# Scaling the layernorm rows on ScalarE instead of VectorE in an eight-core macaron block

### Which function is being tuned?

```python
x = x + 0.5 * ffn(_layernorm(x))
x = x + attention(_layernorm(x))      # causal, 16 heads
x = x + 0.5 * ffn(_layernorm(x))

def _layernorm(x, axis=-1, eps=1e-05):
    m = jnp.mean(x, axis=axis, keepdims=True)
    v = jnp.var(x, axis=axis, keepdims=True)
    return (x - m) / jnp.sqrt(v + eps)

def ffn(h):                           # up 256 -> 1024, down 1024 -> 256
    shared = jnp.square(jax.nn.relu(h @ up_w)) @ down_w
    routed = (h @ expert_w) * (sum of the two largest of h @ gate_w)
    return layernorm_with_gain_and_bias(shared + routed)
```

### What does the change do?

Before, VectorE computes (x - mean) * (1/sd) with one tensor_scalar a tile, 34 tiles in all. After, VectorE computes the reciprocal and one more small operation, shift = -mean/sd, for all tiles of the chunk; ScalarE then computes x * (1/sd) + shift with one Identity activation a tile. The waits for the `xn` buffer (`turned`, `proj_done`) move with it to ScalarE, and VectorE waits for the previous `xn_ready` before it writes the reciprocals anew. ScalarE does this in the event "rows", right behind "root".

```diff
+            def normed(ln, c):
+                act.wait_ge(shift_ready, ln + 1)
+                if ln:
+
+                    act.wait_ge(turned, 2 * ln)
+                if c == OWNC:
+
+                    act.wait_ge(proj_done, OT)
+                for j in range(tiles_of(c)):
+                    last = nc.scalar.activation(xn[:, j], x_tile(c, j), ACT.Identity, bias=shift[:, j:j + 1], scale=rs[:, j:j + 1])
+                last.then_inc(xn_ready, 1)
+
...
+                elif kind == "rows":
+                    normed(LN[tuple(what)], what[1])
...
                 ln = LN[(part, c)]
                 v_.wait_ge(sd_ready, ln + 1)
                 n = tiles_of(c)
+                if ln:
+
+                    v_.wait_ge(xn_ready, ln)
                 link(nc.vector.reciprocal(rs[:, 0:n], sd[:, 0:n]))
-                if ln:
-
-                    v_.wait_ge(turned, 2 * ln)
-                if c == OWNC:
-
-                    v_.wait_ge(proj_done, OT)
-                for j in range(n):
-                    last = nc.vector.tensor_scalar(xn[:, j], x_tile(c, j), mv[:, j, 0:1], rs[:, j:j + 1], ALU.subtract, ALU.mult)
-                last.then_inc(xn_ready, 1)
+                nc.vector.scalar_tensor_tensor(shift[:, 0:n], mv[:, 0:n, 0], -1.0, rs[:, 0:n], ALU.mult, ALU.mult).then_inc(shift_ready, 1)
```

More of the change, by code:

```diff
@@ L325, in build @@
         rs = tiny("rs", [P, TC])
+        shift = tiny("shift", [P, TC])
         stat2 = tiny("stat2", [P, 6])
@@ L400, in build @@
         dve, pool = sem("dve"), sem("pool")
-        stats_done, mv_ready, sd_ready, xn_ready = (sem(n) for n in ("stats_done", "mv_ready", "sd_ready", "xn_ready"))
+        stats_done, mv_ready, sd_ready, shift_ready, xn_ready = (
+            sem(n) for n in ("stats_done", "mv_ready", "sd_ready", "shift_ready", "xn_ready"))
         turned, xT_hi, xT_lo, own_copied = (sem(n) for n in ("turned", "xT_hi", "xT_lo", "own_copied"))
```

### Where does the old version spend its time?

One profiled execution on the slowest core, in us unless ns is written; L12 is line 12 of the kernel. 1 busy time (PEld: TensorE's weight loads), 2 busy tenths in 40 slices (PEclk: granted clock), 3 DMA queues, 4 the chain that ended last, 5 costly groups with the idle time before them and its releaser, 6 DMA issues.

```text
span 333.9 us, 6241 instructions; the slowest of 8 cores (323.6 to 333.9 us)
## 1 busy us (share of the span) xinstructions
PE 261.7 (78%) x2380; PEld 201.6 (60%) x2380; DVE 209.1 (63%) x488; ACT 137.8 (41%) x302; POOL 82.3 (25%) x125
## 2 busy tenths in 40 slices
PE   6596899599986996868899578226397999997594
PEld 6485896489864895546687566113143555554494
DVE  3569789858797675967889740005179687400365
ACT  2375138542285430325112367103043565875251
POOL 2055405752056600325320413000010010100070
PEclk9689699989999997979799899759599999997599
DMA  6930000517715417710004599349200000000000
GB/s 125 306 104 2 1 2 9 126 51 119 103 24 126 118 36 94 100 16 3 0 2 85 145 112 155 92 77 106 37 2 2 1 2 4 2 2 4 0 2 31
DMA packets 23226, 19.44 MB, mean 58 GB/s; under 512 B 6300, under 2 KB 22684, under 8 KB 23196
## 3 DMA queue, kind: packets, MB, share of 16 engines
q1 hardware_dynamic: 23196, 19.04, 30.0%
HBM read 12.85 MB, written 3.80 MB: 50 GB/s over the span
## 4 chain that ended last, share of the span: by engine, by line
PE 39%; DVE 24%; DMA 13%; issue 8%; SPq 6%; ACT 5%; POOL 4%; DVEq 0%; POOLq 0%; ACTq 0%
PE ps L1037 11%; PE ps L1204 7%; SPq L534 6%; PE ps L1101 6%; PE ps L1162 5%; PE ps L1189 5%; DMA K<-k_parts_d 5%; DVE hT L863 5%; DMA q_parts_d<-q_parts 4%; DVE ps L868 2%; POOL sq L631 2%; DVE xn L849 2%; DMA raw_u<-in_up_w 2%; DMA Q<-q_parts_d 1%; DVE wall L815 1%
## 5 line engine op out<-in xcount | busy, mean ns | idle before, releaser
L631 POOL TENSOR_TENSOR sq<-relu 128x512 f32<-128x512 f32 (+1 forms) x40 | 42.6, 1070 | 120.5 <-ACT relu L726 103.9
L784 ACT ACTIVATE pr<-ps 128x512 f32<-128x512 f32 (+3 forms) x96 | 44.8, 474 | 54.7 <-PE ps L1189 52.8
L1037 PE MATMUL ps<-xT,wall 128*128 128x512 f32 (+1 forms) x240 | 61.0, 412 | 6.2 <-DVE xT L856 3.5
L1101 PE MATMUL ps<-wall,hT 128*128 128x256 f32 x384 | 55.2, 296 | 3.7 <-DVE hT L863 3.7
L1037 PEld LDWEIGHTS ps<-xT,wall 128*128 128x128 f32 x240 | 46.0, 213 | 16.0 <-issue 3.7
L1101 PEld LDWEIGHTS ps<-wall,hT 128*128 128x128 f32 x384 | 50.7, 197 | 4.8 <-DVE hT L863 4.4
L868 DVE CUSTOM_DVE_ANT_0 ps<-ps,mask 128x512 f32<-128x512 f32 (+1 forms) x48 | 41.2, 879 | 15.6 <-PE ps L1162 12.0
L863 DVE TENSOR_TENSOR hT<-sq,hT 128x512 fp32r<-128x512 f32 x32 | 31.8, 1004 | 12.9 <-ACT hT L676 7.5
L1162 PE MATMUL ps<-K,Q 128*128 128x512 bf16 x64 | 21.0, 413 | 22.1 <-DMA Q<-q_parts_d 12.2
L1204 PE MATMUL ps<-pr,V 128*17 128x128 f32 (+7 forms) x768 | 33.9, 251 | 1.6 <-ACT sums L795 1.5
L726 ACT ACTIVATE relu<-ps 128x512 f32<-128x512 f32 (+1 forms) x40 | 22.2, 556 | 27.1 <-PE ps L1037 22.8
(11 more groups left out here) (105 smaller groups left out, 369.3 us busy)
## 6 DMA issues: line engine op xcount, KB each, us to landing
k_parts_d<-parts SPq DMA_DIRECT2D x8, 384.0 KB, 3.3
K<-k_parts_d SPq DMA_DIRECT2D x8, 384.0 KB
K<-ones SPq DMA_DIRECT2D x4, 512.0 KB, 5.9
K<-k_parts_d SPq DMA_DIRECT2D x8, 256.0 KB
x<-in_x SPq DMA_DIRECT2D x3, 512.0 KB, 5.4
raw_u<-in_up_w SPq DMA_DIRECT2D x2, 512.0 KB, 7.7
raw_d<-in_down_w SPq DMA_DIRECT2D x1, 1024.0 KB, 9.3
K<-k_parts_d SPq DMA_DIRECT2D x8, 128.0 KB
```

The lines of the kernel that those rows point to most:

```text
L631: nc.gpsimd.tensor_tensor(sq[:, u % 2, 0:width(c)], r, r, ALU.mult).then_inc(sq_done, 1)
L784: nc.scalar.activation(pr[:, e % NPR, :, q0:P], ps[:, bank_of(event), :].rearrange("p (j q) -> p j q", j=G)[:, :, q0:P], ACT.Exp, scale=SC ...
L1037: mm = nc.tensor.matmul(dst, lhs(a, k), rhs(b, k), start=(n == 0), stop=(n == 3 * len(chunks) - 1))
L1101: mm = nc.tensor.matmul(ps[:, 4 + Y_RING[ring] % 2, 0:D], hid[a][:, i, P * j:P * j + P], wd[b][:, i, :], start=(i == 0 and m == 0), stop=( ...
```

### How long did it take before?

| what | value |
|---|---|
| median of 3 executions | 335.77 us (335.6 to 336.85) |
| the profiled execution, its span | 333.9 us on the slowest core, core 5 (cores 323.6 to 333.9 us) |
| TensorE (PE) busy | 261.7 us, 78% |
| VectorE (DVE) busy | 209.1 us, 63% |
| ScalarE (ACT) busy | 137.8 us, 41% |
| GpSimd (POOL) busy | 82.3 us, 25% |
| chain that ended last | PE 39%, DVE 24%, DMA 13%, issue 8%, ACT 5%, POOL 4% |
| granted TensorE clock on core 5 | 0.896 of full speed |

### Faster or slower?

Run time went up by 2.1%.

The change made the kernel slower. The changed kernel took 344.22 us (median of 5, 342.1 us at the lowest), the kernel before 336.28 us on the same chip; the ratio is 1.0208, with a 95% interval from 1.0124 to 1.0291. The ratio leaves out two of the five runs of the changed kernel, at 344.22 and 357.7 us, because the cores of one die ran longer at a lower granted clock in them; the other three took 342.1, 342.46 and 346.91 us. The forecast was 338.2 us, with a range up to 341.5. The direction held, but of the loss (7.9 us between the medians, 7.0 us by the ratio) it had seen about a third.

What follows compares the result with a forecast made beforehand. The prediction took the kernel to be bound by latency between engines in fixed order, not by one engine. It summed 335.8 + 3.2 - 1.3 + 0.7 = 338.4 us and predicted 338.2 us, range 334.3 to 341.5.

Steps and rivals of the forecast that it cites:

- +3.2 us for these three layernorms: Layernorms b among the up projections: +1.0 us uncovered in each of chunks 0, 1, 2, more for chunk 0; +3.2 us.
- -1.3 + 0.7 = -0.6 us for the other six: Layernorm b of chunk 3 -1.3 us; a of chunk 1 and own rows +0.7 us; a of chunks 0, 2, 3 0.
- the gain of 1.3 us at the layernorm b of chunk 3: Masked maxima no longer queue behind 2.47 us of scaling; ScalarE's delayed copies give half of that back: -1.3 us.
- the kernel is bound by latency between engines there: Around the change, engines in fixed order bind, not one engine; of 17.6 us off VectorE some 7 us lie on the chain.
- four activations take 1.7 us: Added on ScalarE: at 475 ns for a scaled activation of this shape, four take some 1.7 us pipelined.
- the fourth relu starts 2.5 us later: Up projections: ScalarE waits from its root for VectorE's reciprocal and shift, then scales; the fourth relu starts 2.5 us later.
- 1.5 us of it are covered: Of the relu's 2.5 us delay, VectorE's freed low parts and ScalarE's 0.85 us idle cover about 1.5 us.
- Three times +1.0 us and more: Up projections: +1.0 us left uncovered, for chunks 0, 1, 2, more for chunk 0, where ScalarE also splits weights.
- the layernorm a of chunk 1 and the own rows get a longer latency, +0.7 us: Layernorm a of chunk 1 and that of the own rows: the shift, about 0.2 us, and slower activations add +0.7 us.

Runs made afterwards that it cites:

- the wait alone: Against the changed kernel, VectorE scales all nine layernorms and ScalarE only waits for the shift, without scaling: 336.66 us, ratio 0.9983.

### Why the prediction named the direction and missed the size

**The main cause of the outcome.** ScalarE works in a fixed order, and in the three layernorms that stand among the up projections of chunks 1 to 3 the change puts a wait for VectorE and 2.07 us of scaling between two relus that TensorE waits for. In chunk 2 that made a standstill of 3.47 us, from the end of ScalarE's square root to its next relu (0.09 us before). TensorE works into two banks, which cover 0.8 us of it, so it stood idle for 2.65 us; some 0.45 us of that was made good later in the stretch. It lost the other 2.2 us, and on six of eight cores 1.6 us more, because its granted clock fell behind the gap. Shown by kernels that change one part each, as ratios to the kernel before: with only these three layernorms on ScalarE the kernel took 339.98 us (1.0105), with these three alone back on VectorE 338.9 us (1.0059), with the whole change 344.22 us (1.0208). And by idle work: seven activations that do nothing for the result, put at that place in the kernel before (standstill 3.35 us), made it 340.91 us (1.0130), while four (1.87 us) left it at 337.85 us (1.0026, not told apart from no change).

**Where the forecast sum failed.** The forecast was +3.2 us for these three layernorms and -1.3 + 0.7 = -0.6 us for the other six (its sum gives 338.4 us, while the figure it ends with is 338.2). By the ratios, the three alone cost 3.5 us and the other six 2.0 us. So the term that was most wrong is the one for the other six, above all the gain of 1.3 us at the layernorm b of chunk 3, which did not come. That +3.2 us lies near 3.5 us is in part luck: the size was wrong in each of the three places, and the errors go both ways, as said below. The clock, which costs most cores 1.6 us in chunk 2 alone, was no term of the sum.

**That the kernel is bound by latency between engines there, and the relief of VectorE gains little.** Right. VectorE lost 10.8 us of busy time, and the kernel became slower.

**That four activations take 1.7 us.** Wrong. They took 2.07 us: one with a scale and a bias per row took 589 ns in the mean, where the forecast had taken over 475 ns from one with a scale alone. The Trainium skill, ScalarE: Activation LUTs, section What ACT_TABLE_LOAD costs, gives 186 ns + 0.833 ns an element for immediate operands and some 93 ns for each operand that is a column of rows. For 256 elements and two such operands that is an estimate of 585 ns; this trace agrees (583 to 603 ns).

**That the fourth relu starts 2.5 us later.** Too small: in chunk 2 it was 3.4 us (3.47 us behind the root, where before it was 0.09). Besides the 0.4 us of work above, the forecast took the new operation on VectorE, the shift, for a small one that ends 0.3 us behind the reciprocal. It ended 0.84 us behind it. It took 0.80 us at that place, together with GpSimd's square, and 0.16 us in the same kernel at the start of chunk 0, where GpSimd was idle:

```profile
7.45 0.16 DVE L861 SCALAR_TENSOR_TENSOR shift<-mv,rs 128x4 f32<-128x4 f32 x1
```

The Trainium skill, SBUF — State Buffer, section SBUF: two separate sides, says that VectorE and GpSimd share one pair of ports, held by one of them for a whole instruction, and that a VectorE operation with two inputs in SBUF needs it against a GpSimd operation that reads SBUF. The shift has two such inputs, and the timeline agrees: the square started first, and both end within 0.02 us of each other (98.61 and 98.63). In chunks 1 and 3 the shift took 0.16 us, and yet the standstill was 3.8 us. There the wait was 1.8 us because a low part of VectorE (1.53 us in chunk 1, 1.21 us in chunk 3) stood ahead of the reciprocal; the forecast had read the wait from chunk 2 alone. Core 6 after, chunk 1:

```profile
55.18 1.53 DVE L874 TENSOR_TENSOR hT<-sq,hT 128x512 fp32r<-128x512 f32 x1
56.62 0.17 DVE L860 RECIPROCAL rs<-sd 128x4 f32<-128x4 f32 x1
...
57.02 2.07 ACT L693 ACTIVATE xn<-x,shift,rs 128x256 f32<-128x256 f32 x4 [1.81 <-DVE shift L861]
```

**That 1.5 us of it are covered.** Nearly right for chunk 2: 1.3 us, the same with the whole change and with four and with seven idle activations. So the cost at full clock was the excess of the pause, 2.2 us in place of the 1.0 us that was forecast.

**The clock was not in the sum.** It had to be: a gap of TensorE of 2.65 us was followed by a fall from 1.00 to half of it (2.4 to 1.2 GHz) on six of eight cores, which lengthened the stretch by 1.6 us. The Trainium skill, TensorE: Matmul & The Clock Gate, section What's actually happening, says that the gate follows how busy the array has been recently. The runs agree: in chunk 2, where four idle activations or the wait alone made the standstill 1.87 us or less, the stretch was equally long on all eight cores within 0.04 us, and the clock full.

**Three times +1.0 us and more.** Wrong as a sum, though its total came out near. In chunk 1 the up projections took 1.0 to 1.3 us more on the two cores with the full clock and 2.4 to 4.0 us more on the others; in chunk 2 2.2 us and 3.8 us; in chunk 3 only 0.3 us on the cores with the full clock, because TensorE waited there for the transfer of K in any case. Nor do the losses add: the 4.4 us that the cores were late at the end of chunk 1's up projections had shrunk to 1.8 us by the first relu of chunk 2; the 5.3 us at the end of chunk 2's stayed. In the chain that ended last, the parts of the queries and keys and their transfers follow there one behind the other, which would explain it; that is read from the chain and was not tested. What takes up the lateness behind chunk 1 was not tested either.

**That the layernorm b of chunk 3 gains 1.3 us.** Wrong. The wait for the masked maximum did shrink, from 2.61 to 0.69 us, as forecast. But TensorE then waited 1.82 us for a copy of V that stands behind the scaling in ScalarE's order. The forecast had charged these late copies with half of the gain; they took all of it. Core 6 after:

```profile
193.71 2.07 ACT L693 ACTIVATE xn<-x,shift,rs 128x256 f32<-128x256 f32 x4 [0.82 <-DVE shift L861]
...
194.40 0.39 PE L1155 MATMUL ps<-K,Q 128*128 128x512 bf16 x1 [0.69 <-DVE mxp L879]
...
195.69 0.60 ACT L767 CAST parts<-rest 128x512 bf16<-128x512 f32 x1
...
196.20 0.63 ACT L774 COPY V<-ps 128x256 f32<-128x256 f32 x2
...
196.61 0.98 PE L1048 MATMUL ps<-wp,xT 128*128 128x256 f32 x6 [1.82 <-ACT V L774]
```

The second line is the masked maximum's matmul with its short wait, the last one TensorE's wait for V. From the last row of chunk 3 to the last copy of V the cores took 22.9 us, against 22.7 us before, and from the last relu of chunk 3 to the first exponential 49.8 us against 49.6 us: no gain.

**That the layernorm a of chunk 1 and the own rows get a longer latency, +0.7 us.** Nearly right. From the reciprocal to the first relu of the own rows it took 5.76 us on all cores, against 5.21 us before; the same for chunk 1 took 13.89 us against 13.53 us, in each case on the cores that were quickest there. Together that is 0.9 us.

**What stays open.** The two halves of the change, timed apart, add up to 1.6%; the whole measured 2.1%, and its interval holds both. Of the 2.0 us that the other six layernorms cost, only the 0.9 us just named and 0.27 us for VectorE's additional operation in chunk 2 were found in the timelines. The last 2 us of the profile's difference arose in the attention, whose code is the same: the same stage took 96.0 to 102.7 us on the cores of the kernel before and 96.4 to 102.2 us after. So the profiles don't show those 2 us to be the change's, nor that they aren't.

### What carries over to other kernels?

Before work is moved to a less busy engine, read from the timeline how long that engine may stand still at the very place before the engine behind it runs out of banks. In chunk 2 here 1.3 us were free and each further us cost a full us, plus the clock; in chunk 3, at full clock, nearly all of 3.8 us was free, because the engine behind was waiting for a transfer. So read each place by itself and don't multiply one place's cost. Count the wait for the producer together with the work: in chunk 2 each was nearly free alone (1.49 us of wait, or 2.08 us of work one up projection later), and together they cost 2.2 us at full clock and 3.8 us on most cores. If such work has to move, try it one step later in the new engine's order, where its input is already there: that brought the kernel from 344.22 us (ratio 1.0208) to 339.19 us (1.0085), though not back to the kernel before.

### What did the runs show of the hardware?

- Four activations with two operands per row took 2.07 us together: the start of one follows the start of the one before it by some 0.5 us ((2.07 - 0.59) / 3), where one alone takes 0.59 us.
- A VectorE operation on 128x4 elements took 0.16 us beside an idle GpSimd and 0.80 us beside a GpSimd square, and ended 0.02 us behind it. At the layernorm b of chunk 3 it took 0.55 us and ended 0.02 us behind a GpSimd subtraction (193.68 and 193.66).
- Behind the same standstill the granted clock fell on some cores and not on others (seven idle activations: 13.56 us with a clock of 1.00 on core 7, 15.16 us with 0.89 on core 5). What one and the same gap costs differs from core to core. With four idle activations, where TensorE's gap was 1.04 us, no core's clock fell in that stretch.
